# Softmax denominators: 128x8 reciprocals through DRAM, or 128x512 reciprocals in place

**Profiler page.** The page is one execution under the profiler, slowest core; times in us unless marked ns, Lnnn a source line. Parts: engine busy times, 40 slices in busy tenths (PEclk is TensorE's granted clock), DMA queues, the critical chain, the costliest instruction groups (busy, mean ns, idle before and its releaser), DMA issues.

```text
span 1141.1 us, 20081 instructions; the slowest of 8 cores (1123.7 to 1141.1 us)
## 1 busy us (share of the span) xinstructions
PE 1029.6 (90%) x6112; PEld 419.7 (37%) x6112; DVE 588.8 (52%) x752; ACT 518.9 (45%) x684; POOL 244.5 (21%) x282
## 2 busy tenths in 40 slices
PE   3688786697999997999999999999999999899998
PEld 1343332232333332343333333333333334344443
DVE  4464565376565654567665665577565310441111
ACT  2544433454555552446565664455655562133310
POOL 5431000014323330002122211004112220053310
PEclk9999899897998998999999999999999999999999
DMA  7955468876799994562533544553533345545553
GB/s 200 238 108 79 75 105 163 161 120 113 131 153 138 162 153 106 141 169 75 138 108 92 131 105 102 142 143 82 132 102 86 103 111 164 153 147 156 149 175 111
DMA packets 96089, 148.96 MB, mean 131 GB/s; under 512 B 34154, under 2 KB 38762, under 8 KB 94442
## 3 DMA queue, kind: packets, MB, share of 16 engines
q10 hardware_dynamic: 48640, 86.01, 27.7%
q0 software_dynamic: 3280, 23.86, 15.9%
q1 hardware_dynamic: 44068, 37.81, 14.1%
HBM read 157.52 MB, written 29.49 MB: 164 GB/s over the span
## 4 chain that ended last, share of the span: by engine, by line
PE 64%; DMA 17%; DVE 7%; issue 5%; SPq 2%; ACT 2%; POOL 1%; ACTq 1%; DVEq 0%; POOLq 0%
PE ps L934 39%; PE ps L925 10%; DMA rinv<-rscr 7%; PE ps L909 6%; PE ps L892 4%; DMA rscr<-dinv 4%; DMA xt<-xr 3%; DVE mpart L1238 3%; DMA mrow<-mneg 2%; PE ps L867 2%; DVE xn L1307 1%; PE ps L879 1%; PE ps L967 1%; ACT Pt L1137 1%; DVE attn L1301 1%
## 5 line engine op out<-in xcount | busy, mean ns | idle before, releaser
L1238 DVE TENSOR_REDUCE mpart<-ps 128x2 f32<-128x1024 f32 (+2 forms) x320 | 340.6, 1064 | 239.7 <-PE ps L892 146.2
L1137 ACT ACTIVATE Pt<-ps 128x1024 bf16<-128x1024 f32 (+1 forms) x320 | 286.9, 896 | 275.8 <-PE ps L909 149.9
L934 PE MATMUL ps<-xn,ring 128*128 128x512 bf16 x1536 | 367.6, 383 | 10.7 <-DVE actg L1328 9.5
L934 PEld LDWEIGHTS ps<-xn,ring 128*128 128x128 bf16 x1536 | 149.1, 98 | 193.5 <-issue 28.2
L764 POOL TENSOR_TENSOR h<-actg,upc 128x512 bf16<-128x512 f32 x96 | 121.4, 1264 | 368.8 <-ACT upc L1177 350.7
L925 PE MATMUL ps<-Pt,VO 128*128 128x512 bf16 (+3 forms) x640 | 177.6, 360 | 0.0
L934 PE MATMUL ps<-h,ring 128*128 128x512 bf16 x768 | 177.5, 379 | 0.0
L892 PE MATMUL ps<-K,Q 33*128 33x512 bf16 (+3 forms) x640 | 114.3, 352 | 39.0 <-DVE mpart L1238 38.8
L1328 DVE SCALAR_TENSOR_TENSOR actg<-th,ps 128x512 f32<-128x512 f32 x96 | 65.9, 686 | 129.3 <-ACT th L1170 126.6
L909 PE MATMUL ps<-Q,K 33*128 33x512 bf16 (+3 forms) x640 | 116.4, 360 | 8.3 <-ACT Pt L1137 6.4
L934 PEld LDWEIGHTS ps<-h,ring 128*128 128x128 bf16 x768 | 74.5, 98 | 87.5 <-issue 1.7
(11 more groups left out here) (69 smaller groups left out, 559.9 us busy)
## 6 DMA issues: line engine op xcount, KB each, us to landing
ring<-wscr ACTq DMA_DIRECT2D x320, 256.0 KB, 3.4
xt<-xr SPq DMA_DIRECT2D x16, 512.0 KB, 9.5
rinv<-rscr SPq DMA_DIRECT2D x64, 128.0 KB, 5.4
resid<-xT SPq DMA_DIRECT2D x32, 256.0 KB, 6.2
out<-resid SPq DMA_DIRECT2D x32, 256.0 KB, 4.1
wscr<-wgT POOLq DMA_DIRECT2D x24, 256.0 KB, 6.3
wscr<-wuT POOLq DMA_DIRECT2D x24, 256.0 KB, 6.9
wscr<-wdT POOLq DMA_DIRECT2D x24, 256.0 KB, 8.9
```

The costliest lines, as they stand in the source:

```text
L934: mm = e.matmul(fb, ring[t % RING][:, k * 128:(k + 1) * 128], rhs[k], start=(first and k == 0), stop=(last and k == 7))
L1137: e.activation(Pt[n % 2].rearrange("p (a t) -> p a t", a=2)[:, :, off:512], S_PS.rearrange("p (a t) -> p a t", a=2)[:, :, off:512], AF.Exp ...
L1238: e.reduce_max(mpart[G % 2].rearrange("p (a x) -> p a x", a=2)[:, :, qt * 4 + rd:qt * 4 + rd + 1], A_PS.rearrange("p (a t) -> p a t", a=2) ...
```

**Old kernel.**

| what | value |
| --- | --- |
| median of 3 executions | 1145.44 us (1145.32 to 1161.41) |
| the profiled execution, and its span | 1142.65 us, 1141.1 us |
| PE busy | 1029.6 us, 90% |
| DVE (VectorE) busy | 588.8 us, 52% |
| ACT (ScalarE) busy | 518.9 us, 45% |
| DVE reductions of maxima, `mpart<-ps` | 320, 340.6 us |
| DVE waits before a division for `rinv<-rscr` | 7, 35.0 us together |
| `rinv<-rscr`, issue to landing | 5.4 us median, 15.8 us at most |
| PE busy from 105 to 215 us, and from 215 to 330 us | 86.68 of 110 us, 96.18 of 115 us |
| PE busy from 330 to 590 us, and from 590 to 960 us | 242.17 of 260 us, 364.54 of 370 us |

**Reference program.**

```python
q1, k1 = (x @ Wq1.T), (x @ Wk1.T)      # 16 heads x 4
q2, k2 = (x @ Wq2.T), (x @ Wk2.T)      # 16 heads x 8
v = x @ Wv.T                           # 16 heads x 64
logits = (q1 . k1) * (q2 . k2) * 32 ** -0.5    # causal mask, then softmax over the keys
x = x + (softmax(logits) @ v) @ Wo.T + bo      # its input x is layernorm(x)
x = x + (silu(x @ wg.T) * (x @ wu.T)) @ wd.T   # its input x is layernorm(x), w * 1/127
```

**Modification.** The two small DMAs into columns, the 128x8 reciprocal, the store to DRAM and the broadcast load are gone. In their place two DMAs read a row of sums in SBUF and write it to the 64 partitions of its head, and VectorE inverts the whole 128x512 tile in place, right ahead of the two multiplies. Divisions come 8 slots after the pair's last slot in chunk 0 and 10 in the others (before: 11, 9, 15 and 12). The first ten residual tiles are loaded through ScalarE's DMA queue, one in each slot from slot 36, instead of through SyncE's in slots 33 to 38. At the end of the slots the last pair's sums are sent ahead of the stores and loads that used to be put in the last slot.

```diff
-def inverse_lag(G):
-    return 7 if G // 8 == 1 else 4
-INVERT = {slot_of_pair(G) + NK[G // 8] + inverse_lag(G): G for G in range(8 * NCH - 1)}
 def divide_slot(G):
-    s = slot_of_pair(G) + NK[G // 8] + (11 if G < 7 else 9 if G == 7 else 15 if G < 16 else 12)
+    s = slot_of_pair(G) + NK[G // 8] + (8 if G < 8 else 10)
     if G // 8 == 1:
         s = max(s, slot_end(("wo", 0, 7)) + 1)
...
+FIRST_RES = {SLOT0[1] + 4 + r: r for r in range(NRES)}
-    RES_LOAD_AT.setdefault(min(slot_end(("down", (_r - NRES) // 8, (_r - NRES) % 8)) + 4, NSLOT - 1), []).append(_r)
+    RES_LOAD_AT.setdefault(slot_end(("down", (_r - NRES) // 8, (_r - NRES) % 8)) + 4, []).append(_r)
-        STORE_AT.setdefault(min(slot_end(_key) + 2, NSLOT - 1), []).append(_key)
+        STORE_AT.setdefault(slot_end(_key) + 2, []).append(_key)
...
+            def spread_sums(G):
                 b = G % 2
                 u = un[un_buf(G)]
                 e.wait_ge(un_ev, G + 1)
                 if G >= 2:
                     e.wait_ge(nrm, G - 1)
+                e.dma_start(out=sums[b][0:64, :],
+                            in_=u[64:65, 0:512].rearrange("p (a t) -> p a t", a=1).to_broadcast([1, 64, 512])).then_inc(ld_sums[b], 16)
+                e.dma_start(out=sums[b][64:128, :],
+                            in_=u[63:64, 512:1024].rearrange("p (a t) -> p a t", a=1).to_broadcast([1, 64, 512])
+                            ).then_inc(ld_sums[b], 16)
...
-                if SLOT0[1] + 1 <= n < SLOT0[1] + 7:
-                    if n == SLOT0[1] + 1:
-                        for k in range(16):
-                            wait_staged(e, k)
-                    load_res(n - SLOT0[1] - 1)
-                if n == SLOT0[1] + 2:
-                    e.wait_ge(s_exp, SLOT0[1])
-                    for r in range(6, NRES):
-                        load_res(r)
...
             G = 8 * NCH - 1
-            sums_to_columns(G)
-            inverses_out(G)
-            inverses_in(G)
+            spread_sums(G)
+            for n in range(NSLOT, NSLOT + 8):
+                for (_, cc, m) in STORE_AT.get(n, ()):
+                    store(cc, m)
+            for n in range(NSLOT, NSLOT + 8):
+                for r in RES_LOAD_AT.get(n, ()):
+                    load_res(r)
...
+                if n in FIRST_RES:
+                    r = FIRST_RES[n]
+                    if r == 0:
+                        for k in range(16):
+                            wait_staged(e, k)
+                        e.wait_ge(s_exp, SLOT0[1])
+                    e.dma_start(out=resid[r], in_=xT[r % 8 * 128:(r % 8 + 1) * 128, r // 8 * 512:(r // 8 + 1) * 512]
+                                ).then_inc(ld_res[r], 16)
...
             def divide(G):
                 c, p, b = G // 8, G % 8, G % 2
                 to = attn_of(c)[p]
-                e.wait_ge(ld_rinv[b], 32 * (G // 2 + 1))
+                e.wait_ge(ld_sums[b], 32 * (G // 2 + 1))
+                e.reciprocal(sums[b], sums[b]).then_inc(den_inv, 1)
...
                 u = un[un_buf(G)]
-                e.tensor_mul(to[0:64, :], u[0:64, 0:512], rinv[b][0:64, :])
-                e.tensor_mul(to[64:128, :], u[64:128, 512:1024], rinv[b][64:128, :]).then_inc(nrm, 1)
+                e.wait_ge(den_inv, G + 1)
+                e.tensor_mul(to[0:64, :], u[0:64, 0:512], sums[b][0:64, :])
+                e.tensor_mul(to[64:128, :], u[64:128, 512:1024], sums[b][64:128, :]).then_inc(nrm, 1)
```

More of the change, by code:

```diff
@@ L294 @@
         SMALL_AT.setdefault(_e + 1, []).append(("sums", _G))
-        SMALL_AT.setdefault(_e + inverse_lag(_G), []).append(("out", _G))
-        SMALL_AT.setdefault(_e + (6 if _G == 7 else inverse_lag(_G) + 3), []).append(("in", _G))
 assert all(MAX_SLOT[G] + 6 <= slot_of_pair(G) for G in range(3, 8 * NCH))
@@ L390, in build @@
     wscr = nc.dram_tensor("wscr", [80, 128, 1024], BF16).ap()
-    rscr = nc.dram_tensor("rscr", [2, 2, 512], F32).ap()
     BASE = 16896
@@ L409, in build @@
     U = X + RING * 2048
-    rinv = [sb(f"rinv_{i}", [128, 512], F32, U + 8192 + i * 2048) for i in range(2)]
+    sums = [sb(f"sums_{i}", [128, 512], F32, U + 8192 + i * 2048) for i in range(2)]
     AT = U + 12288
@@ L461, in build @@
     mrow = [sb(f"mrow_{i}", [128, 128], BF16, CO + 2368 + i * 256) for i in range(2)]
-    dcol = [sb(f"dcol_{i}", [128, 8], F32, CO + 2880 + i * 32) for i in range(2)]
-    dinv = [sb(f"dinv_{i}", [128, 8], F32, CO + 2944 + i * 32) for i in range(2)]
     ident = sb("ident_sb", [128, 128], BF16, CO + 3008)
@@ L495, in build @@
     ld_qrow = [sem(f"ld_qrow{i}") for i in range(4)]
-    ld_dcol = [sem(f"ld_dcol{i}") for i in range(2)]
-    st_dinv = [sem(f"st_dinv{i}") for i in range(2)]
-    ld_rinv = [sem(f"ld_rinv{i}") for i in range(2)]
+    ld_sums = [sem(f"ld_sums{i}") for i in range(2)]
     ld_res = [sem(f"ld_res{i}") for i in range(NRES + 4)]
@@ L608, in max_rows @@
                 e.dma_start(out=Q33[c][p][96:97, :], in_=mt[4:8, :]).then_inc(ld_qrow[G % 4], 16)
-            def sums_to_columns(G):
+            def spread_sums(G):
                 b = G % 2
@@ L614, in sums_to_columns @@
                 if G >= 2:
[L615 to L630, removed]
-                    e.wait_ge(nrm, G - 1)
-                for hh in range(2):
-                    e.dma_start(out=rinv[b][hh * 64:(hh + 1) * 64, :],
-                                in_=rscr[b][hh:hh + 1, :].to_broadcast([64, 512])).then_inc(ld_rinv[b], 16)
+                    e.wait_ge(nrm, G - 1)
+                e.dma_start(out=sums[b][0:64, :],
[3 more added lines that the diff above has]
+                            ).then_inc(ld_sums[b], 16)
             def load_res(r):
@@ L681, in _ @@
                         max_rows(G)
-                    elif what == "sums":
-                        sums_to_columns(G)
-                    elif what == "out":
-                        inverses_out(G)
-                    else:
-                        inverses_in(G)
-                if SLOT0[1] + 1 <= n < SLOT0[1] + 7:
-                    if n == SLOT0[1] + 1:
-                        for k in range(16):
-                            wait_staged(e, k)
-                    load_res(n - SLOT0[1] - 1)
-                if n == SLOT0[1] + 2:
-                    e.wait_ge(s_exp, SLOT0[1])
-                    for r in range(6, NRES):
-                        load_res(r)
+                    else:
+                        spread_sums(G)
                 if n == SLOT0[3] + 1:
@@ L1282, in half_products @@
                              f_bank(("eb", c, m))).then_inc(f_sem(("eb", c, m)), 1)
[L1284 to L1289, removed]
             def divide(G):
@@ L1344, in _ @@
                     na += 1
-                if n in INVERT:
-                    invert_sums(INVERT[n])
                 if n in DIVIDE:
@@ L1357, in _ @@
             G = 8 * NCH - 1
-            invert_sums(G)
             for key in TAIL[:3]:
```

**Predicted.** The prediction took TensorE, waiting on VectorE's reductions with one buffer of maxima, to bound the stretch where the change acts. It summed 1145 + 55 - 25 = 1175 us, and gave 1173 us, range 1124 to 1205.

**After the run.** New time over old: 1.0707, so slower.

| kernel | median | ratio to the kernel before |
| --- | --- | --- |
| before | 1145.32 us | 1 |
| changed | 1227.81 us | 1.0707, 95% interval 1.0657 to 1.0758 |

The forecast was 1173 us, with a range that ended at 1205. The direction was right and the size was too small by more than half.

The account below looks back on a forecast made before the run.

Parts of the forecast that it names:

- TensorE, by the one buffer of maxima, is the limit: In the stretch where the change acts, TensorE's in-order maxima rounds wait for VectorE's reductions; VectorE is only 52% busy.
- The reciprocal of 128x512 takes 3.3 us: VectorE's inversion: 5 to 7 ns per element plus a fixed part, an estimated 3.3 us (2.6 to 3.8).
- a 197 ns row: Profile row for VectorE's 128x8 reciprocal in the kernel before, from which the forecast worked out the long reciprocal.
- Some 0.8 us of a reciprocal can be hidden: At each of 31 inversions some 0.8 us is hidden and TensorE stalls about 2.4 us; 28 count, making 67 us.
- the row read for it: Profile row of a division in the kernel before: the second reduction behind it waits 0.70 us for TensorE.
- The discount: In stages 0 and 1, some 12 us of the 67 us of stalls fall where TensorE is idle anyway.
- Net cost 55 us: TensorE's stalls at the inversions, 67 us, less some 12 us that fall into idle time.
- The shorter way of the sums: Two DMA hops per pair removed and residual loads no longer colliding with these transfers: gain 25 us.
- stalls behind late transfers: TensorE's waits for reductions behind late inverses (8.8, 8.0 and a few small ones), about 20 us, would go.
- the last pair's wait: TensorE's wait of 5.6 us for the last pair would go too.
- a reciprocal as quick as the reductions: VectorE's inversion would take 0.7 us and cost nearly nothing, giving about 1124 us; no chance of its own given.

**Why the forecast had the direction right and the size wrong.**

The main cause of the loss is the length of the block in which VectorE inverts 128x512 sums. It takes 3343 ns in one instruction, and for that time VectorE does none of the reductions that TensorE waits for, in order and with one buffer. With that reciprocal cut to 8 columns the changed kernel took 1122.24 us instead of 1227.81, so it is worth 106 us. With the same columns inverted in four pieces of 941 ns, spread over four slots, it took 1131.67 us. VectorE then worked more, and all but 9 of the 106 us were gone.

- **TensorE, by the one buffer of maxima, is the limit, and VectorE's load by itself is not.** Right. VectorE's reciprocals are 107 us of work in one block each and 120 us in four pieces; the first form costs 106 us, the second 9.
- **The reciprocal of 128x512 takes 3.3 us, worked out from a 197 ns row and a fixed part of 140 to 158 ns.** Right: 3343 ns. Other sizes measured 941 ns for 128 columns and 1743 for 256, so 143 ns are fixed, and an element takes 6.25 ns. The Trainium skill, page "VectorE: DVE Perf Modes", section "First, the fixed hardware budget", describes the reciprocal as an iterative divide with a repeat count of 8, and the same page's section "Specifications" gives 0.96 GHz. If each repeat took a cycle, that would be an estimated 8.3 ns per element; the measured 6.25 ns decides.
- **Some 0.8 us of a reciprocal can be hidden, so each division stalls TensorE by about 2.4 us, 67 us in all and 55 after a discount.** Right for the single wait: a division in the chunk of pairs 16 to 23 showed 2.45 us, 0.9 us less than its reciprocal of 3.34, though the row read for it (a reduction that waited 0.70 us for TensorE) does not give the 0.8. The sum was somewhat small. Over the slots of core 1 TensorE's idle time is 62.9 us longer with the inversion than without it, where 55 were priced.
- **The discount: 12 of these 67 us are hidden in the first two chunks, where TensorE is idle anyway.** Near in size. On core 1, from the copy of pair 0's product to that of pair 15, the inversion added 23.3 us of idle time (62.2 against 38.9) for 14 divisions, 1.7 us each, so some 10 us of the 14 times 2.4 did not appear. In the rest of the slots it added 39.5 us for 15 divisions at which TensorE waited, 2.6 us each. Whether the 10 us are waits that fell into idle time was not tried. The first two chunks still lost 42.4 us, because their matmuls also took 19.0 us longer with the inversion.
- **Net cost 55 us, so nothing is lost beside the waits.** This is the step that failed: the sum priced only TensorE's waits and put the slower matmuls behind them at nothing, without a reason. Behind most of the waits the granted clock falls (25 of 29 on core 1); one of 2.45 us was followed by 4 us at a mean of 0.65, largely at 1.2 GHz. The same 4869 matmuls took 824.41 us with the inversion and 787.21 us without: 37.2 us. That idle TensorE is the cause was shown by filling: with repeated score matmuls, which change no value, put ahead of 21 of the waits, TensorE's own work took 24.4 us less, and the kernel took 1211.80 us instead of 1227.81, although TensorE ran some 644 more matmuls and VectorE's reciprocals were unchanged.
- **The shorter way of the sums saves 25 us, 20 of them stalls behind late transfers and 5.6 the last pair's wait.** Right in sum: the changed kernel without the inversion took 1122.24 us, 0.9773 of the kernel before, which is 26 us of 1145. On core 1 the slots took 17.2 us less (858.61 against 841.46) and the time behind them 6.1 us less (184.1 against 178.0); the stretch from pair 7 to pair 15 alone fell from 196.3 to 170.0 us, and two other stretches grew. Which part of this comes from the missing DRAM hops, the changed division slots and the residual loads moved to ScalarE's queue was not tried separately.
- **On the other side, a reciprocal as quick as the reductions would give 1124 us.** That case did not come, but its price was right: the kernel that hardly inverts took 1122.24 us.

On core 1, the change as a whole: 1140.2 us before, 1115.1 with the change but without inversion (25.1 saved), and 1216.6 with it (101.5 lost, 62.9 idle and 37.2 clock in the slots and 1.4 elsewhere). The forecast had 25 saved and 55 lost (1175 us, given as 1173). The missing 46 us are the 37.2 of the clock, 7.9 by which the waits were set too low (62.9 against 55) and 1.4 elsewhere.

Left open: the first chunk. From pair 0 to pair 7 the kernel without inversion took 104.4 us on core 1 and the kernel before 94.7. From pair 23 on, another stretch is 3.8 us longer (202.2 against 198.4). No run told why.

**What to carry to other kernels.**

Price work on a side engine by the longest single block that it puts between two steps the main engine waits for, not by the engine's busy share: 107 us in blocks of 3.34 us cost 106 us, and 120 us in blocks of 0.94 us cost 9. When a change makes TensorE wait again and again, add the matmuls at the lower clock behind each wait to the sum; here that was 37 us on top of 63 us of waits. A stage in which the main engine is idle anyway gave only a small discount: some 10 us of 34 in waits, and its matmuls slowed down like the others.

**What the runs showed of the hardware that was not expected.**

- A wait of 2.45 us, with TensorE fully busy on both sides, was followed by 4 us at a granted clock of 0.65; with 1.22 us of wait at the same place the clock stayed at 1.00. The length of the wait alone does not decide it, as the clock also stayed at 1.00 behind waits of 2.67 and 2.58 us elsewhere on that core.
- More TensorE work made the kernel faster: 45.2 us of matmuls with no use of their own brought 61.9 us back, 37.5 of idle time and 24.4 of clock.
- VectorE's f32 reciprocal ran at 6.25 ns per element and 143 ns fixed (1743 ns for 256 columns, 3343 for 512), 6 times the 1.04 ns per element of a reduction.
